# Six plain float32 LSTM steps, state rests on VectorE and a re-cut order of work in a graph, LSTM and attention kernel

**Trace summary.** How to read it: one execution, slowest core, us unless ns; L and a number is a source line. 1 busy time by engine, 2 the same in 40 slices (tenths; PEclk the granted TensorE clock), 3 DMA queues, 4 the chain that set the end, 5 groups by cost and what they waited for, 6 DMA issues and landing times.

```text
span 116.8 us, 2201 instructions; the slowest of 8 cores (116.1 to 116.8 us)
## 1 busy us (share of the span) xinstructions
PE 108.5 (93%) x765; PEld 100.2 (86%) x765; DVE 91.5 (78%) x269; ACT 80.6 (69%) x209; POOL 23.5 (20%) x35
## 2 busy tenths in 40 slices
PE   5879999999989999999999999999999999999930
PEld 2569998896879999998999999989979999999920
DVE  0122643999999799998999979868889999977981
ACT  4005049896997978838396784788488989879850
POOL 1000304063070400020040000000315035303870
PEclk9999999999999999999999999999999999999999
DMA  3898899200000000000000000000000000000063
GB/s 77 193 254 115 276 343 293 79 0 0 0 6 6 0 0 0 6 0 0 0 0 0 0 6 0 0 0 0 0 0 6 3 0 3 0 6 0 0 226 133
DMA packets 4042, 5.92 MB, mean 51 GB/s; under 512 B 576, under 2 KB 2880, under 8 KB 3904
## 3 DMA queue, kind: packets, MB, share of 16 engines
q1 hardware_dynamic: 3888, 5.66, 17.9%
q10 hardware_dynamic: 144, 0.13, 0.4%
HBM read 4.74 MB, written 1.05 MB: 50 GB/s over the span
## 4 chain that ended last, share of the span: by engine, by line
PE 64%; DVE 14%; ACT 9%; DMA 4%; POOL 3%; issue 1%; SPq 1%; DVEq 0%
PE bank L727 61%; DMA weight_xT_sb<-weight_x_t 4%; ACT gate L555 3%; POOL hidden_lo L384 2%; DVE cell L657 2%; DVE y L697 1%; PE bank L799 1%; ACT h1T L536 1%; PE bank L736 1%; POOL rstd L481 1%; DVE final L670 1%; DVE mixing L604 1%; SPq L430 1%; DVE state_hi L670 1%; DVE state_lo L642 1%
## 5 line engine op out<-in xcount | busy, mean ns | idle before, releaser
L555 ACT ACTIVATE gate<-bank,gate_bias 128x256 f32<-128x256 f32 (+2 forms) x92 | 41.4, 526 | 10.4 <-PE bank L727 10.3
L727 PE MATMUL bank<-state_hi,wih_hi 128*128 128x256 f32 (+2 forms) x92 | 27.0, 317 | 0.0
L727 PE MATMUL bank<-state_hi,wih_lo 128*128 128x256 f32 (+2 forms) x92 | 26.0, 306 | 0.0
L481 POOL TENSOR_TENSOR rstd<-rstd,neg_half 128x2 f32<-128x2 f32 x16 | 11.1, 703 | 40.9 <-DVE rstd L408 40.9
L727 PEld LDWEIGHTS bank<-state_hi,wih_hi 128*128 128x128 f32 x92 | 17.4, 189 | 1.6 <-DVE state_lo L642 0.3
L727 PEld LDWEIGHTS bank<-state_hi,wih_lo 128*128 128x128 f32 x92 | 17.4, 189 | 0.4
L727 PE MATMUL bank<-state_lo,wih_hi 128*128 128x256 f32 (+2 forms) x92 | 16.5, 310 | 0.0
L541 ACT ACTIVATE gate<-cell 128x256 f32<-128x256 f32 (+2 forms) x26 | 12.1, 474 | 5.3 <-DVE cell L662 3.5
L727 PEld LDWEIGHTS bank<-state_lo,wih_hi 128*128 128x128 f32 x92 | 13.3, 189 | 0.7 <-DVE state_lo L642 0.3
L727 PE MATMUL bank<-hidden_hi,whh_hi 128*128 128x256 f32 (+1 forms) x44 | 12.4, 305 | 0.0
L727 PE MATMUL bank<-hidden_hi,whh_lo 128*128 128x256 f32 (+1 forms) x44 | 11.9, 294 | 0.0
(11 more groups left out here) (94 smaller groups left out, 225.8 us busy)
## 6 DMA issues: line engine op xcount, KB each, us to landing
x<-wih_t SPq DMA_DIRECT2D x4, 256.0 KB, 8.1
x_sb<-x SPq DMA_DIRECT2D x1, 1024.0 KB, 10.9
out<-y SPq DMA_DIRECT2D x8, 128.0 KB, 2.1
weight_xT_sb<-weight_x_t SPq DMA_DIRECT2D x7, 128.0 KB, 4.8
mixed_probT<-whh_t SPq DMA_DIRECT2D x3, 256.0 KB, 8.2
third_sb<-third SPq DMA_DIRECT2D x1, 448.0 KB, 8.7
weight_xT_sb<-weight_x_t SPq DMA_DIRECT2D x1, 192.0 KB, 2.9
first_sb<-first ACTq DMA_DIRECT2D x1, 128.0 KB, 3.1
```

Source lines behind the costliest of these rows:

```text
L481: ins = tt(columns_of, columns_of, neg_half[:, 0:b - a], ALU.pow)
L555: act.activation(gate_tile(n, gate), gate_psum(n, gate), ACT.Tanh, bias=gate_bias[:, w:w + 1], scale=(1.0 if gate == GG else 0.5) * (1.0 i ...
L727: return nc.tensor.matmul(dst, lhsT, rhs, start=start, stop=stop)
```

**Old kernel.**

| | before |
|---|---|
| time, median of 3 runs | 118.38 us (118.2 to 118.47) |
| profiled execution: its time, its span on the slowest core | 118.58 us, 116.8 us |
| TensorE matmuls (PE) | 108.5 us busy, 93% |
| VectorE (DVE) | 91.5 us, 78% |
| ScalarE (ACT) | 80.6 us, 69% |
| GpSimd (POOL) | 23.5 us, 20% |
| chain that ended last, by engine | PE 64%, DVE 14%, ACT 9%, DMA 4%, POOL 3% |

**Computes.**

```python
h = relu(einsum('ts,bsh->bth', adj, x @ Wg0 + bg0))        # x [128,128,128], adj [128,128]
h = relu(einsum('ts,bsh->bth', adj, h @ Wg1 + bg1))
for p in range(1, 5):                                      # skip p: LSTM over windows of p positions
    nw = T // p
    wins = h[:, :nw * p, :].reshape(B * nw, p, H)
    last = lstm_last(Wih[p-1], Whh[p-1], bih[p-1], bhh[p-1], wins)   # p steps, gates i f g o
    h = h.at[:, arange(nw) * p + (p - 1), :].set(last.reshape(B, nw, H))
x = layernorm(x + h)
Q, K, V = x @ Wq + bq, x @ Wk + bk, x @ Wv + bv
scores = where(adj == 0, -1e9, Q K^T * scale + adj * alpha)
refined = softmax(scores) @ V @ Wo + bo + x
delta = gamma * (adj @ refined - refined)
x = layernorm(x + refined + delta * (adj.sum(1) > 0))
```

**Change tried.**

- `HF` replaces `HH` and `HL` in steps 19, 20 and 23, beside 21, 24 and 25 that have it already. The `HI` and `LO` of steps 18, 19 and 22 fall away. `whi:6` and `wlo:6`, the parts of skip 4's hidden weights, are still computed.
- The rests `LO:4`, `LO:6`, `LO:9` and `LO:15`, and the rests of weights `wlo:2` and `wlo:6`, go from GpSimd to VectorE; GpSimd keeps `wlo:0`, `wlo:4` and the roots.
- The serial chains that prepare gate bias, affine, mixing and mask on VectorE are cut into jobs of their own, spread over the order.
- The load of `third` (identity, adj, attention's weights) is issued ahead of skip 3's weights, not after skip 4's.
- All five orders (TensorE, VectorE, ScalarE, GpSimd, stores) and the list of banks are new.

```diff
 PE_ORDER = """
-XW:0 XW:1 AGG1:0 AGG1:1 HW:0 XW:2 HW:1 XW:3 AGG2:0 AGG2:1 AGG1:2 AGG1:3 IH:1 IL:1 HW:3 IH:0 IL:0 HW:2 AGG2:3 IH:6 IL:6
...
-HL:16 IH:17 IL:17 IH:18 IH:19 IL:18 IL:19 HH:17 HL:17 HH:19 HL:19 IH:21 IH:20 IL:20 IL:21 HH:20 HL:20 IH:22 IH:23 MT:0
-IL:22 IL:23 HF:21 HH:23 HL:23 IH:25 IH:24 LNT:0 IL:24 FOLD:0 LNT:1 HF:24 LNT:2 LNT:3 IL:25 XT:0 RES:0 RES:1 XT:1 HF:25
...
-MA:7 MA:3 OUT:2 VAL:4 RES:7 OUT:7 OUT:3 MA:6 VAL:5 RES:6 MA:5 MA:4 OUT:6 RES:4 OUT:4 RES:5 OUT:5
+XW:0 XW:1 AGG1:0 AGG1:1 XW:2 HW:0 HW:1 XW:3 AGG2:0 AGG2:1 AGG1:3 IH:0 IL:0 HW:3 IH:1 AGG1:2 IL:1 AGG2:3 HW:2 IH:4 IL:4
...
+HL:16 IH:17 IL:17 IH:18 IL:18 IH:19 IL:19 HH:17 HL:17 HF:19 IH:21 IL:21 IH:20 IL:20 HF:20 IH:22 MT:0 IL:22 IH:23 IL:23
+HF:21 HF:23 IH:24 IL:24 LNT:2 LNT:0 LNT:3 FOLD:0 LNT:1 HF:24 IH:25 IL:25 RES:2 XT:2 XT:0 HF:25 KQ:2 KQ:0 XT:3 VAL:0
...
+VAL:6 MA:6 OUT:0 MA:5 RES:6 OUT:6 RES:5 MA:4 OUT:5 MA:3 RES:4 OUT:4 RES:3 OUT:3
 """
 POOL_ORDER = """
-wlo:0 wlo:2 wlo:4 wlo:6 LO:6 LO:4 LO:9 LO:15 rs1:0 rs1:1 rs1:3 rs1:2 rs1:7 rs1:6 rs1:4 rs1:5 rs2:0 rs2:1 rs2:2 rs2:7
-rs2:3 rs2:6 rs2:4 rs2:5
+wlo:0 wlo:4 rs1:2 rs1:0 rs1:3 rs1:1 rs1:7 rs1:6 rs1:5 rs1:4 rs2:2 rs2:1 rs2:7 rs2:0 rs2:6 rs2:5 rs2:4 rs2:3
 """
...
-STORES = [2, 1, 7, 0, 3, 6, 4, 5]
+STORES = [1, 2, 0, 7, 6, 5, 4, 3]
...
+SETUP = ("gba", "gbb", "gb", "asa", "as", "aff", "rsum", "par", "keep", "mixa", "mix", "fold", "mt", "maska", "mask")
...
             load_weights(hh_loaded, raw_hh, whh_t, 2, 2)
+            sp.dma_start(third_sb[:], third).then_inc(third_loaded, 16)
             load_weights(ih_loaded, raw_ih, wih_t, 3, 1)
             load_weights(hh_loaded, raw_hh, whh_t, 3, 2)
             load_weights(ih_loaded, raw_ih, wih_t, 4, 1)
             load_weights(hh_loaded, raw_hh, whh_t, 4, 2)
-            sp.dma_start(third_sb[:], third).then_inc(third_loaded, 16)
             sp.dma_start(x_sb[:], x).then_inc(x_loaded, 16)
...
+                if stage == "rsum":
+
+                    dve.wait_ge(third_loaded, 16)
+                    return dve.reduce_sum(row_sum, const["adj"], AX.X)
...
                 if stage == "mix":
-
-                    dve.wait_ge(third_loaded, 16)
-                    end("rowsum", dve.reduce_sum(row_sum, const["adj"], AX.X))
-                    dve.wait_ge(done["rowsum"], 1)
-                    end("parent", ts(parent, row_sum, 0.0, gamma_col, ALU.is_gt, ALU.mult))
-                    dve.wait_ge(done["parent"], 1)
-                    end("keep", ts(keep, parent, -1.0, 1.0, ALU.mult, ALU.add))
-                    dve.wait_ge(done["keep"], 1)
-                    end("diag", ts(diagonal[:], const["ident"], keep, None, ALU.mult))
-                    dve.wait_ge(done["diag"], 1)
+                    dve.wait_ge(done["mixa"], nth("mixa", 0))
```

More of the change, by code:

```diff
@@ L50 @@
 PE_ORDER = """
-XW:0 XW:1 AGG1:0 AGG1:1 HW:0 XW:2 HW:1 XW:3 AGG2:0 AGG2:1 AGG1:2 AGG1:3 IH:1 IL:1 HW:3 IH:0 IL:0 HW:2 AGG2:3 IH:6 IL:6
-AGG2:2 IH:3 IH:2 IL:3 IL:2 IH:7 IH:4 HH:7 IL:4 IL:7 HL:7 IH:5 IH:10 IH:8 IL:10 IL:5 IL:8 IH:9 HH:5 HL:5 IH:11 IL:9
-IL:11 HH:9 HL:9 HH:11 HL:11 IH:12 IL:12 IH:13 IL:13 IH:14 HH:13 HL:13 IL:14 IH:15 IL:15 IH:16 IL:16 HH:14 HL:14 HH:16
-HL:16 IH:17 IL:17 IH:18 IH:19 IL:18 IL:19 HH:17 HL:17 HH:19 HL:19 IH:21 IH:20 IL:20 IL:21 HH:20 HL:20 IH:22 IH:23 MT:0
-IL:22 IL:23 HF:21 HH:23 HL:23 IH:25 IH:24 LNT:0 IL:24 FOLD:0 LNT:1 HF:24 LNT:2 LNT:3 IL:25 XT:0 RES:0 RES:1 XT:1 HF:25
@@ L56 @@
-VAL:1 KQ:0 VAL:0 XT:3 KQ:1 SCORE:0 XT:2 LNT:7 SCORE:1 LNT:6 KQ:2 KQ:3 LNT:4 LNT:5 VAL:3 SCORE:2 MA:0 XT:7 SCORE:3
-VAL:2 KQ:7 VAL:7 MA:1 OUT:0 XT:6 SCORE:7 RES:3 XT:4 RES:2 OUT:1 KQ:6 MA:2 XT:5 KQ:4 SCORE:6 KQ:5 VAL:6 SCORE:4 SCORE:5
-MA:7 MA:3 OUT:2 VAL:4 RES:7 OUT:7 OUT:3 MA:6 VAL:5 RES:6 MA:5 MA:4 OUT:6 RES:4 OUT:4 RES:5 OUT:5
+XW:0 XW:1 AGG1:0 AGG1:1 XW:2 HW:0 HW:1 XW:3 AGG2:0 AGG2:1 AGG1:3 IH:0 IL:0 HW:3 IH:1 AGG1:2 IL:1 AGG2:3 HW:2 IH:4 IL:4
+IH:3 IL:3 IH:5 AGG2:2 IH:6 IL:6 IL:5 IH:2 IL:2 HH:5 HL:5 IH:10 IL:10 IH:7 HH:7 IL:7 HL:7 IH:8 IH:11 IL:8 IL:11 HH:11
@@ new lines @@
+HL:11 IH:9 IH:12 IL:12 HH:9 IL:9 HL:9 IH:13 IL:13 HH:13 HL:13 IH:14 IH:15 IL:14 IL:15 HH:14 HL:14 IH:16 IL:16 HH:16
+HL:16 IH:17 IL:17 IH:18 IL:18 IH:19 IL:19 HH:17 HL:17 HF:19 IH:21 IL:21 IH:20 IL:20 HF:20 IH:22 MT:0 IL:22 IH:23 IL:23
+HF:21 HF:23 IH:24 IL:24 LNT:2 LNT:0 LNT:3 FOLD:0 LNT:1 HF:24 IH:25 IL:25 RES:2 XT:2 XT:0 HF:25 KQ:2 KQ:0 XT:3 VAL:0
+SCORE:2 XT:1 RES:1 KQ:3 LNT:7 LNT:6 LNT:5 VAL:1 LNT:4 SCORE:0 VAL:3 KQ:1 VAL:2 MA:2 XT:7 RES:7 SCORE:3 SCORE:1 KQ:7
+XT:6 OUT:2 VAL:7 XT:5 SCORE:7 KQ:6 XT:4 KQ:5 VAL:5 SCORE:6 KQ:4 SCORE:5 MA:1 MA:0 SCORE:4 MA:7 VAL:4 RES:0 OUT:1 OUT:7
@@ L70 @@
-ep2:1 iv:5 st2:7 st2:2 ep2:2 iv:4 ep2:7 pr:4 st2:3 ep2:3 ma:5 nm2:2 st2:6 ep2:6 st2:4 ep2:4 st2:5 ep2:5 nm2:4 nm2:5
+z1:0 z1:1 z2:0 z2:1 z1:2 z1:3 l2:0 gba:0 wlo:1 asa:0 wlo:2 gbb:0 gb:0 l2:1 wlo:3 C:0 rsum:0 z2:3 HI:0 H:0 LO:0 l2:3
+maska:0 C:1 wlo:5 z2:2 H:1 as:0 HI:1 C:4 LO:1 wlo:6 C:3 l2:2 H:4 HI:3 HI:4 H:3 LO:4 C:6 LO:3 C:2 HI:6 TF:5 H:6 HI:2
+LO:6 H:2 mask:0 TI:5 C:10 C:5 LO:2 H:10 HI:10 TI:7 TF:7 H:5 LO:10 C:7 C:8 HI:5 HI:7 H:7 LO:5 LO:7 par:0 HI:8 TI:11 H:8
+TF:11 LO:8 C:12 C:11 HI:12 H:12 TF:9 LO:12 TI:9 H:11 C:9 keep:0 HI:11 LO:11 HI:9 H:9 TI:13 TF:13 C:13 LO:9 HI:13
@@ new lines @@
+mixa:0 H:13 LO:13 C:15 H:15 HI:15 LO:15 TF:14 TI:14 C:14 HI:14 H:14 TI:16 LO:14 TF:16 C:16 mix:0 HI:16 H:16 C:18 LO:16
+H:18 TF:17 TI:17 TI:19 TF:19 C:19 C:17 H:19 H:17 HI:17 LO:17 TI:20 TF:20 C:20 aff:0 H:20 C:22 mt:0 H:22 TI:21 TF:21
+C:21 TI:23 H:21 TF:23 C:23 y1:2 H:23 st1:2 y1:0 y1:3 ep1:2 st1:0 st1:3 ep1:0 y1:1 TI:24 ep1:3 TF:24 C:24 nm1:0 H:24
+st1:1 fold:0 ep1:1 nm1:1 TI:25 TF:25 C:25 va:0 H:25 sc:2 y1:7 y1:6 st1:7 iv:2 ep1:7 y1:4 y1:5 st1:6 nm1:7 st1:5 ep1:6
+ep1:5 st1:4 sc:0 nm1:6 ep1:4 nm1:5 sc:1 nm1:4 sc:3 iv:0 va:7 sc:7 iv:1 pr:1 sc:6 st2:2 iv:7 va:5 pr:7 sc:5 ma:1 sc:4
@@ L71 @@
+iv:6 ma:0 ma:7 pr:6 iv:5 iv:3 ep2:2 st2:7 ep2:7 st2:1 iv:4 ep2:1 st2:0 ep2:0 pr:4 nm2:1 st2:6 ep2:6 nm2:7 st2:5 ma:3
+ep2:5 nm2:6 st2:4 ep2:4 st2:3 ep2:3 nm2:4 nm2:3
 """
 ACT_ORDER = """
-g1:0 g1:1 whi:0 h2:1 whi:1 g1:3 whi:2 h2:0 g1:2 Gi:1 Gg:1 Go:1 TC:1 Gg:0 whi:6 Gi:0 whi:4 h2:3 Go:0 Gg:6 whi:3 h2:2
-Gi:6 TC:0 Go:6 TC:6 Gi:3 Gg:3 Gg:2 Gi:2 Go:3 TC:3 Go:2 TC:2 Gi:4 Gg:4 Go:4 Gf:7 Gi:7 Gg:7 whi:5 TC:4 Gg:10 Gi:10 Go:10
-Gg:8 Go:8 Gi:8 TC:10 Go:7 TC:8 Gf:5 Gg:5 Gi:5 TC:7 Go:5 TC:5 Gi:9 Go:9 Gg:9 Gf:9 Gi:11 Gg:11 Gf:11 Go:11 Gi:12 Gg:12
@@ L76 @@
[L76 to L80, removed]
@@ L81 @@
-va:5 ma:4 nm2:7 nm2:3 nm2:6
+g1:0 g1:1 whi:0 whi:1 h2:0 whi:2 h2:1 g1:3 whi:3 Gi:0 Gg:0 whi:4 Go:0 TC:0 g1:2 Gg:1 whi:5 h2:3 Gi:1 Go:1 Gi:4 TC:1
+Go:4 Gg:4 whi:6 Gi:3 Gg:3 h2:2 Go:3 TC:4 TC:3 Gi:6 Go:6 Gg:6 Gi:2 Gg:2 Go:2 TC:6 Gf:5 TC:2 Go:10 Gg:5 Gi:5 Go:5 Gi:10
+Gg:10 Gg:7 TC:10 Gi:7 TC:5 Gf:7 Go:7 Gi:8 Go:8 Gg:8 TC:7 TC:8 Gg:11 Gi:11 Gf:11 Gi:12 Gg:12 Go:12 Go:11 TC:12 Gi:9
+Gf:9 Go:9 Gg:9 TC:11 TC:9 Gi:13 Gg:13 Gf:13 Go:13 TC:13 Gi:15 Go:15 Gg:15 TC:15 Gf:14 Go:14 Gi:14 Gg:14 TC:14 Gg:16
+Gi:16 Go:16 Gf:16 TC:16 Gi:18 Gg:18 Go:18 TC:18 Gi:17 Gf:17 Gg:17 Gi:19 Gg:19 Gf:19 Go:19 TC:19 Go:17 TC:17 Gi:20
@@ L82 @@
+Gg:20 Gf:20 Go:20 TC:20 Gg:22 Gi:22 Go:22 TC:22 Gg:21 Gi:21 Gf:21 Go:21 Gg:23 Gi:23 TC:21 Gf:23 Go:23 TC:23 Gg:24
+Gi:24 Gf:24 nm1:2 Go:24 TC:24 nm1:3 xt:0 xt:2 Gg:25 Gi:25 Gf:25 kq:2 Go:25 xt:3 TC:25 kq:0 xt:1 ex:2 pr:2 kq:3 va:3
+kq:1 va:2 xt:7 va:1 ma:2 ex:0 kq:7 xt:6 ex:1 xt:5 pr:0 kq:6 xt:4 kq:5 ex:7 kq:4 ex:6 ex:5 ex:3 ex:4 pr:5 va:6 ma:6
+pr:3 ma:5 nm2:2 ma:4 va:4 nm2:0 nm2:5
 """
 POOL_ORDER = """
-wlo:0 wlo:2 wlo:4 wlo:6 LO:6 LO:4 LO:9 LO:15 rs1:0 rs1:1 rs1:3 rs1:2 rs1:7 rs1:6 rs1:4 rs1:5 rs2:0 rs2:1 rs2:2 rs2:7
@@ L132 @@
             TURNS.setdefault(GATE_PRODUCTS[gate], []).append(n)
-BANKS = [0, 1, 2, 3, 4, 5, 6, 7, 0, 1, 2, 3, 4, 6, 5, 7, 1, 3, 2, 0, 4, 6, 5, 7, 3, 1, 0, 2, 6, 7, 5, 4, 3, 1, 6, 2, 0,
[4 rows of a table removed]
+BANKS = [0, 1, 2, 3, 4, 5, 6, 7, 0, 1, 2, 3, 5, 6, 4, 7, 0, 2, 1, 3, 5, 6, 4, 1, 0, 7, 3, 2, 4, 5, 6, 1, 0, 7, 4, 6, 5,
[4 rows of a table added]
 N_BANKS = 8
-STORES = [2, 1, 7, 0, 3, 6, 4, 5]
+STORES = [1, 2, 0, 7, 6, 5, 4, 3]
 N_WARM = 8
@@ L151 @@
            "SCORE": "sc", "MA": "ma", "RES": "nm2"}
-STEPS = ("zeros", "half", "bsum", "gb0", "affsum", "rowsum", "parent", "keep", "diag", "mask0", "root")
+STEPS = ("zeros", "half", "root")
+SETUP = ("gba", "gbb", "gb", "asa", "as", "aff", "rsum", "par", "keep", "mixa", "mix", "fold", "mt", "maska", "mask")
 def is_split(step):
@@ L569, in setup @@
             def setup(stage):
-                if stage == "gb":
[L572 to L576, removed]
+                if stage == "gba":
+                    dve.wait_ge(columns_loaded, 16)
+                    return tt(bias_sum[:], bih, bhh, ALU.add)
+                if stage == "gbb":
+                    dve.wait_ge(done["gba"], nth("gba", 0))
+                    return ts(gate_bias[:], bias_sum[:], 0.5, None, ALU.mult)
+                if stage == "gb":
+                    dve.wait_ge(done["gbb"], nth("gbb", 0))
                     return cp(gate_bias[:, GG:n_gates:4], bias_sum[:, GG:n_gates:4])
```

(42 more changed lines are left out.)

**Forecast.** TensorE was taken as the bound almost throughout, busy 108.5 of 116.8 us. About +1.0 us of added TensorE work and -0.74 us of waits gone summed to +0.3 us, hence 118.6 us, range 117.5 to 119.5 us.

**After the run.** The kernel now needs 1.3% less time.

The changed kernel takes 117.04 us where the kernel before takes 118.57 us beside it (medians of 20 runs each); the ratio is 0.9868, with a 95% interval of 0.9853 to 0.9883. It is 1.3% faster, and the forecast was 118.6 us. Ratios leave out the few slow runs, in which one die or both ran some per cent longer at a lower clock.

A forecast was written before the change was run, and what follows sets the result against it.

The forecast's parts named there:

- TensorE waits only twice, 0.7 to 0.8 us in all are to be had: TensorE, after its inputs have arrived: two waits, 0.5 and 0.3 us, were all the relief of VectorE and GpSimd could save.
- The wait listed as 0.5 us for a rest from GpSimd: First of TensorE's two counted waits: 0.5 us for a rest computed on GpSimd, expected to go.
- the one listed as 0.3 us for a hidden state: Second of TensorE's two counted waits: 0.3 us for the hidden state of a plain float32 step, expected to go.
- TensorE's 108.5 busy of 116.8 us: Whole kernel: TensorE's matmuls bound it almost throughout, busy 108.5 of 116.8 us, against 91.5 us on VectorE.
- The setup jobs, the earlier load and the lighter GpSimd lie beside a TensorE that has work queued: Cut setup jobs, earlier load of attention's constants, GpSimd's lighter work: beside a TensorE with work queued; no separate size given.
- the way to the other side: Unlisted small holds vanish with quicker rests and new order, the end shortens: 117.6 us; faster by over 0.2%, chance 0.34.
- A step that becomes plain float32 adds 0.21 us, three add 0.63 us, and two more returns to float32r 0.38 us, about 1.0 us: Extra TensorE work: plain step 1.64 us against twelve split matmuls 1.43 us; with type changes, about +1.0 us.
- two more returns to float32r: Split steps after plain ones on TensorE: each change of type costs 0.19 us, two more add 0.38 us.
- the plain step that was read: TensorE's plain float32 step of 256 columns, read as 77.76 - 76.12 = 1.64 us.
- the forecast that they cost more than they save: Whole sum on TensorE: about +1.0 us of work against -0.74 us of waits gone, +0.3 us; slower by over 0.2%, chance 0.42.
- The end after the last product has the same form: After the last product: last statistics, root and normalisation keep their form in both orders; nothing counted.

**Why the prediction was wrong.**

**The outcome and its main cause.** The change made the kernel 1.3% faster, 117.04 against 118.57 us, because TensorE is held less, that is, less time passes in which its next product could start but for something that it waits for. From the start of its first product to that of its last it takes 104.8 us instead of 106.8 us in the median core: its undisturbed work grew from 101.0 to 101.9 us, and its holds fell from 5.8 to 2.9 us. Two parts of the change remove most of them, and only in the new order of work: the rests of the state, which TensorE's split products need, are computed on VectorE and not on GpSimd, and three more steps are plain float32. The changed kernel with both undone has a ratio of 0.9973 to the kernel before, and 5.1 us of holds. With the rests alone moved on these orders the ratio is 0.9889, and the holds in skip 1 to 3 are 0.86 us instead of 1.78 us; with the float32 steps too it is 0.9868, and the holds in skip 4 and attention are 0.8 us instead of 2.1 us. That last step in the ratio is within its noise; without the rests on VectorE, the float32 steps took it from 0.9973 to 0.9936. In the old order the rests alone gave no difference, 118.72 against 118.61 us, and with the float32 steps beside them the kernel was 0.45% slower, 119.43 against 118.90 us.

**"TensorE waits only twice, 0.7 to 0.8 us in all are to be had": the step that failed.** It read the list of waits as the sum of all holds, and left out a third wait of that list, 0.2 us in attention. In the starts of the products TensorE was held for 5.8 us before the change, 4.5 us of it in the LSTMs and attention. The wait listed as 0.5 us for a rest from GpSimd cost 0.75 us by the starts, the one listed as 0.3 us for a hidden state 0.54 us, the third 0.45 us; a step of skip 3 was held for 0.5 us and had no line in the list. The prediction took TensorE's 108.5 busy of 116.8 us for a bound that leaves nothing; the products' own undisturbed distances need 101 us. The Trainium skill says in "Perfetto Trace Analysis", section "Tensor Engine Instruction (MATMUL, LD_WEIGHTS)", that the end of a TensorE instruction in a profile is estimated, not observed. The trace agrees: a record of 0.32 us is followed by the next start after 0.16 us.

**"The setup jobs, the earlier load and the lighter GpSimd lie beside a TensorE that has work queued": wrong for two of the three; the load was not tried alone.** GpSimd's rests slow VectorE. With the four rests put back on GpSimd in the changed kernel the time was 117.79 us, and on every core one instruction of VectorE took 1.04 to 1.09 us beside one of them instead of 0.51 us; the product that needed VectorE's next hidden state was then held for 0.54 us more. The setup can hold TensorE too. With the four small jobs that build the mixing matrix moved ahead of an input of the graph convolution, near 22 us, the ratio was 0.9954 instead of 0.9868, and TensorE was held for 1.03 us at that input. In the kernel before they stood behind it and held nothing there, so this is a price that the old order did not pay. The prediction named small unlisted holds as the way to the other side, at 117.6 us, and gave a faster kernel a chance of 0.34; the measured 117.04 us lies beyond even that.

**"A step that becomes plain float32 adds 0.21 us, three add 0.63 us, and two more returns to float32r 0.38 us, about 1.0 us": the sum came out by luck, its parts did not.** The undisturbed work grew by 0.94 us. A plain step takes 8 records of 0.216 us, 1.73 us, against 12 of 0.118 us, 1.42 us, so three add 0.93 us. There is no cost of changing the type: the record before the change of type is followed by the next start after 0.03 us instead of 0.216 us, and the first record after it takes the missing 0.19 us. That 0.19 us had been taken from the plain step and booked as a cost of the return; and the plain step that was read, 1.64 us, held 0.10 us of waiting behind its first record (the same kind of step takes 1.54 us from start to start in the changed kernel). Each step was so priced 0.10 us too low, 0.3 us in all, and the returns 0.38 us too high. The Trainium skill says in "FP8 and Floating Point Precision", section "TensorE Precision Notes", that true float32 takes four passes through the array. By that rule a plain product would take 4 x 0.118 = 0.47 us, an estimate; the trace has 0.43 us.

**What float32 steps give back: missed.** They need no rounded part and no rest, so VectorE sheds six instructions in skip 4, and TensorE waits only for the hidden state itself. In the new order, with the split steps put back, the holds in skip 4 and attention were 2.1 us and with plain steps 0.8 us: 1.35 us against 0.94 us of extra work. In the old order, beside the rests on VectorE, they gave back only 0.5 us in skip 4; there the forecast that they cost more than they save was right.

**"The end after the last product has the same form": right.** It took 5.0 us before and 4.9 us after.

**What stays open.** Which part of the new order lets the other two pay was not taken apart: the places of the jobs, the weight rests on VectorE, the cut chains, the earlier load and the banks were only run together, as 0.3%. It is not that VectorE is freer. Between 20 and 46 us it was busy for 24.6 of 26 us before and for 25.1 us in the changed kernel (median cores); between 46 and 80 us it was busy for 29.7 us before, 27.4 us in the changed kernel and 27.6 us in the old order with both parts, yet skip 4 was held for 0.44 us in the changed kernel and for 1.23 us in that one. One cost of the new order was not removed: two of the eight cores, the slowest among them, are held for 1.4 us ahead of the first LSTM product, because ScalarE splits weights that land late ahead of the state which this product reads. No run put that split back alone.

**What to carry to other kernels.**

Measure TensorE's holds by the distance from start to start against the undisturbed distance of the same form, job by job; the list of waits and the busy share hide anything under a few tenths of a microsecond, and here that was 5% of the time. Where the engine that feeds it is nearly full, a hold that is removed at one job can come back at the next, as the rests did in the old order. How full the feeding engine was did not tell a good order from a bad one here; what stood directly ahead of an urgent value did. Look there for small jobs that could stand later, and for an instruction of a neighbour engine that slows this one. A slower form of product on the bounding engine can pay if it takes work and a dependency off the engine that feeds it, but only if both are measured in the order in which they will run.

**What the runs showed of the hardware.**

VectorE and GpSimd held each other up. An instruction of VectorE with two inputs in SBUF, 128x336, took 1.04 to 1.09 us on each of eight cores with a rest on GpSimd beside it, and 0.51 us with GpSimd idle. The instruction that makes the mixing matrix took 1.26 us before the change, with GpSimd at a weight rest beside it, and 0.35 us after it, at 62.6 us with GpSimd idle; the diagonal ahead of it took 0.55 and 0.28 us. Both engines of before, on the slowest core, first VectorE, then GpSimd, whose line merges two instructions:

```profile
25.71 0.55 DVE L602 TENSOR_SCALAR diagonal<-third_sb,small 128x128 f32<-128x128 f32 x1
26.30 1.26 DVE L604 SCALAR_TENSOR_TENSOR mixing<-third_sb,small,diagonal 128x128 f32<-128x128 f32 x1
```

```profile
24.42 3.00 POOL L468 TENSOR_TENSOR whh_lo<-mixed_probT,whh_hi 128x512 fp32r<-128x512 f32 x2 [4.75 <-ACT whh_hi L496]
```

And the same two instructions after the change:

```profile
L612 DVE TENSOR_SCALAR diagonal<-third_sb,small x1: 282/282/282, 54.1 to 54.1; 128x128 f32<-128x128 f32 x1
L615 DVE SCALAR_TENSOR_TENSOR mixing<-third_sb,small,diagonal x1: 346/346/346, 62.6 to 62.6; 128x128 f32<-128x128 f32 x1
```

The mixing matrix was done at 27.56 us, 0.14 us after GpSimd's pair ended at 27.42 us, as if it had been let in only then. In the other direction GpSimd's rest for step 6, 128x256, took 2.3 us where the one for step 9, of the same size, took 0.85 us. The Trainium skill says in "SBUF — State Buffer", section "SBUF: two separate sides", that the two engines take the port pair that they share as an exclusive lock for a whole instruction, also against a VectorE instruction with two SBUF inputs; the mixing matrix has two, and the trace agrees. The diagonal has one full input and took 0.49 to 0.55 us beside GpSimd, which no run here explains.
